# Where tanh and the feature matmuls stand in a strip of a two-layer graph network

## The chip, the core and the metric

The kernel runs on one core of one Trainium2 chip. The metric is the device time of one execution, in microseconds (us). A core has five engines that run their own instruction queues and meet only at semaphores: TensorE (PE, matmuls; PEld is its loading of weights), VectorE (DVE), ScalarE (ACT), GpSimd (POOL) and SyncE (SP, which here issues most transfers).

## The reference

Two graph layers over N = 8192 nodes with D = 64 features each and one dense weighted adjacency matrix `adj` (8192 x 8192, float32, 268 MB), each on a normalised input and with a residual:

```
h = relu(layernorm(x))
x = x + tanh([h, t] @ W1 + b1) @ W2 + b2 + adj @ (h @ B.T) - rowsum(adj) * (h @ B.T)
h = relu(layernorm(x))
x = x + relu(attention(h, adj))        # 8 heads of 8 features
```

The attention adds -1e10 * (1 - adj) to its scores. As adj holds values below 1, the largest entry of a row decides that row's softmax, and the kernel gathers the features of that neighbour alone; a general path in full exists behind a flag and is not taken here.

## The kernel before

The matrix arrives as 128 chunks of 2 MB, 8 chunks (NC) to a strip, 16 strips (S) of 512 rows (W). Chunks go through a ring of 6 slots in the core's own memory. SyncE loads a chunk into a slot as soon as TensorE (`pe_chunk`) and VectorE (`hi_done`) have finished the chunk that was there. For each chunk TensorE does `products` (8 matmuls, adj times h into `acc`) and `sums` (8 matmuls with ones, into `row_sums`), and VectorE folds the chunk into running maxima.

When a strip is complete there is work on the strip as a whole, and it is woven into the next strip. In TensorE's order (`strip`, L800), with prev the strip before: wait for `rows_copied` of prev; sums of chunks 0 and 1; `turn_maxima(prev)` (transposes for the search of the largest entry); `turn_sums(prev)` (L758), which needs the copies of acc and row_sums and the tanh output `hidden`; products 0 to 3; sums 2 to 5; `turn_h1(prev)`; products 4 to 7, the last of which sets `acc_full`; `features(prev)` (L793); sums 6 and 7; `mlp_hidden` (L750) of this strip, which sets `hid_ready`.

ScalarE runs `finish_strip(s)` (L425) once per strip: wait for `acc_full`, copy acc (L428); wait for the last `pe_chunk`, copy row_sums (L430, sets `rows_copied`); tanh of ps_hid (L417, waits for `hid_ready`); wait for turn_sums, copy its result (L433); copy h for the next strip (L422, sets `strip_h_done`); square root (L437); relu (L440); copy of the features (L442) and the issue of their store (L446). Tanh and square root need different function tables, so each comes with a table load of its own. VectorE's part for prev (search, residual, layernorm) lies between its folds.

The strip loop is written as 5 turns of 3 strips (NR, LAP), after strip 0, whose matmuls are woven with the first layernorm. The last strip is finished behind the loop, and then come a search, 64 gathers by GpSimd and 8 stores.

Around the change nothing is planned by a program: the order is that of the lines, and each engine takes its instructions in order. So an instruction that waits holds up everything behind it on its engine.

Of the kernel before, what the change touches and what calls it, by code (L numbers as in the profile page):

```python
# [53 lines left out]
def build(nc, x, adj, adj_t, w1, w1_t, b1, t_in, w2, b2, b_t, w_gat, w_gat_t, att_self, att_neigh, bias, out):  # L54
    with ExitStack() as ctx:
# [175 lines left out]
        def slot(n):  # L231
            return ring[:, (n % RING) * CB * W:(n % RING + 1) * CB * W]

        def strip_at(r, u):
            return r * LAP + u
# [4 lines left out]
        def at_slot(u, c):  # L240
            return (u * NC + c) % RING
# [139 lines left out]
        @block.scalar  # L381
        def _(act):
            act.wait_ge(pool_const, 12)

            def square(g):
                act.wait_ge(pro_centred, g + 1)
                if g >= 2:
                    act.wait_ge(pro_var, g - 1)
                act.activation(squares[g % 2][:, :], x_pb[:, g * CB:(g + 1) * CB, :].rearrange("p b d -> p (b d)"),
                               ACT.Square).then_inc(pro_squared, 1)  # L390

            def deviation(g):
                act.wait_ge(pro_var, g + 1)
                act.activation(pstat[:, 3, g * CB:(g + 1) * CB], pstat[:, 2, g * CB:(g + 1) * CB], ACT.Sqrt,
                               bias=eps[:, :], scale=1.0 / D).then_inc(pro_std, 1)

            def place(g):

                act.wait_ge(pro_turned, g + 1)
                act.copy(h_by_pair[:, 2 * g:2 * g + 2], pro_banks[g % 2].rearrange("d (f m p) -> d f m p", f=2, m=2))\  # L400
                    .then_inc(pro_h, 1)

            for g in range(NC + 2):
                if g < NC:
                    square(g)
                if g >= 2:
                    place(g - 2)
                if g < NC:
                    deviation(g)
            act.wait_ge(w_ext_ready, 1)  # L410
            for k in range(2):
                half = slice(k * D, (k + 1) * D)
                act.copy(w_ext[half, k * FA + D:(k + 1) * FA], ps_feat[half, 0, 0:2 * HEADS]).then_inc(w_ext_done, 1)

            def tanh(s):
                act.wait_ge(hid_ready, s + 1)
                act.activation(hidden[:, :], ps_hid[:, :], ACT.Tanh, bias=hid_bias[:, 3:4])\  # L417
                    .then_inc(hid_done, 1)

            def strip_h(s):  # L420

                act.copy(h_strip[:, :].rearrange("d (m q) -> d m q", q=P), h_by_m[:, :, bass.ds(s * P, P)])\  # L422
                    .then_inc(strip_h_done, 1)

            def finish_strip(s, last=False):  # L425

                act.wait_ge(acc_full, s + 1)
                act.copy(acc_sb[:, :], acc[0][:, :]).then_inc(acc_copied, 1)  # L428
                act.wait_ge(pe_chunk, s * NC + NC)
                act.copy(row_sb[:, :], row_sums[:, :]).then_inc(rows_copied, 1)  # L430
                tanh(s)
                act.wait_ge(acc_turned, s + 1)
                act.copy(acc_tq[:, :, :], ps_acc[:, :, 0:D + 1]).then_inc(acc_tq_done, 1)  # L433
                if not last:
                    strip_h(s + 1)
                act.wait_ge(var_done, s + 1)
                act.activation(stat[:, 3, :], stat[:, 2, :], ACT.Sqrt, bias=eps[:, :], scale=1.0 / D)\  # L437
                    .then_inc(std_done, 1)
                act.wait_ge(h1_turned, s + 1)
                act.activation(h1_t[:, :], (ps_hid if last else ps_turn)[:, 0:W // 2], ACT.Relu).then_inc(h1_t_done, 1)  # L440
                act.wait_ge(feat_ready, s + 1)
                act.copy(feats[:, bass.ds(s * (TB * FA), TB * FA)],  # L442
                         ps_feat[:, :, :].rearrange("q t f -> q (t f)")).then_inc(feat_done, 1)
                act.wait_ge(feat_done, s + 1)
                dst = feats_by_q[:, bass.ds(s, 1), :].rearrange("q a (k d) -> q (a k) d", d=D)
                act.dma_start(dst, feats_v[:, bass.ds(s * TB, TB), 0:D]).then_inc(feat_stored, 16)  # L446

            act.wait_ge(pro_h, NC)
            strip_h(0)
            act.wait_ge(dve_const, 4)  # L450
            with act.Fori(0, NR) as r:
                for u in range(LAP):
                    finish_strip(strip_at(r, u))
            finish_strip(S - 1, last=True)

            act.wait_ge(flag_done, 1)
            general = act.value_load(flag[0:1, 0:1], min_val=0, max_val=1)
            with act.If(general != 0):
                with act.Fori(0, NB * HEADS) as n:
                    act.wait_ge(gen_max, n + 1)  # L460
                    act.activation(ring[:, 2 * N:3 * N], ring[:, 2 * N:3 * N], ACT.Exp, bias=gap[:, 1, 0:1], accum_out=gap[:, 2, 0:1])\
                        .then_inc(gen_exp, 1)
# [258 lines left out]
        def _(pe):  # L721
# [9 lines left out]
            def arrived(r, u, c):  # L731
                pe.wait_ge(chunk_in[at_slot(u, c)], landed(r, u, c))

            def products(u, c):

                for b in range(CB):
                    at = (b % 2) * D
                    last = pe.matmul(acc[0][at:at + D, :], x_pb[:, c * CB + b, :], slot(at_slot(u, c))[:, b * W:(b + 1) * W],  # L738
                                     start=(c == 0 and b < 2), stop=(c == NC - 1 and b >= CB - 2))
                return last  # L740

            def sums(u, c):

                for b in range(CB):
                    at = (b % 4) * QUAD
                    last = pe.matmul(row_sums[at:at + QUAD, :], ones_cols[:, :], slot(at_slot(u, c))[:, b * W:(b + 1) * W],  # L746
                                     start=(c == 0 and b < 4), stop=(c == NC - 1 and b >= CB - 4))
                return last

            def mlp_hidden(s):  # L750
                pe.wait_ge(strip_h_done, s + 1)
                for k in range(2):
                    last = pe.matmul(ps_hid[:, :].rearrange("c (m k q) -> c k m q", m=2, k=2)[:, k],  # L753
                                     w1_sb[:, k * HID:(k + 1) * HID], h_strip[:, :],
                                     start=True, stop=True)
                last.then_inc(hid_ready, 1)
# [22 lines left out]
            def turn_maxima(s):  # L779
                pe.wait_ge(runmax_done, s + 1)  # L780
                for k in range(TB):
                    last = pe.transpose(ps_turn[:, k * P:(k + 1) * P], runmax[:, k * P:(k + 1) * P], ident[:, :])  # L782
                last.then_inc(runmax_turned, 1)
# [9 lines left out]
            def features(s):  # L793
                pe.wait_ge(h1_t_done, s + 1)
                for m in range(2):
                    last = pe.matmul(ps_feat[:, 2 * m:2 * m + 2, :].rearrange("q t f -> q (t f)"),  # L796
                                     h1_t[:, m * P:(m + 1) * P], w_ext[:, :], start=True, stop=True)
                last.then_inc(feat_ready, 1)

            def strip(r, u):  # L800

                prev = strip_at(r, u - 1)
                pe.wait_ge(rows_copied, strip_at(r, u))
                for c in (0, 1):
                    arrived(r, u, c)
                    sums(u, c)
                turn_maxima(prev)
                turn_sums(prev)
                for c in (0, 1):
                    products(u, c).then_inc(pe_chunk, 1)  # L810
                for c in (2, 3):
                    arrived(r, u, c)
                    products(u, c)
                for c in (2, 3):
                    sums(u, c).then_inc(pe_chunk, 1)
                for c in (4, 5):
                    arrived(r, u, c)
                    sums(u, c)
                turn_h1(prev, ps_turn)
                for c in (4, 5):  # L820
                    products(u, c).then_inc(pe_chunk, 1)
                for c in (6, 7):
                    arrived(r, u, c)
                    last = products(u, c)
                last.then_inc(acc_full, 1)
                features(prev)
                for c in (6, 7):
                    sums(u, c).then_inc(pe_chunk, 1)
                mlp_hidden(strip_at(r, u))

            pe.wait_ge(pool_const, 3)
# [104 lines left out]
```

## Time and profile before

| | |
|---|---|
| median of 3 executions | 894.07 us (893.42 to 894.64) |
| profiled execution | 894.07 us, of which the span of the profile is 892.2 us |
| PE (TensorE) busy | 764.5 us, 86% |
| DVE (VectorE) busy | 731.1 us, 82% |
| POOL (GpSimd) busy | 173.6 us, 19% |
| ACT (ScalarE) busy | 117.3 us, 13% |
| data moved by DMA | 282.23 MB, mean 316 GB/s |
| mean granted TensorE clock | 0.942 of full |

The span runs from the first to the last instruction. Up to about 75 us the first strip and the layernorm run, then 15 strips until about 788 us, then the gathers. Times in the rows are microseconds from the start of the span. A row of a timeline gives start, duration, engine, line, operation, the tiles written and read, their shapes, the count, and in brackets the idle time of the engine before it and what ended that.

### The profile page before, as it was taken

Reading aid. Unit: us, or ns where it says so; the run is one execution under the profiler, and the core shown is the slowest. Engines: PE = TensorE matmul, PEld = TensorE weight load, DVE = VectorE, ACT = ScalarE, POOL = GpSimd, SP = SyncE. Lnnn points to the kernel's source line nnn. Section 1 sums busy time; section 2 is a strip of 40 time slices with the busy share of each in tenths; the row PEclk is TensorE's granted clock in tenths of the full one; section 3 lists DMA queues with packets and bytes.
Section 4 is the critical chain, followed back from the end, with each engine's and each line's share of the span. In section 5 each row is a group of like instructions: output and inputs, shape, how many; then the busy total and the mean of one; then the engine's idle time right before and its main releaser. Section 6 shows DMA issues by size and latency. Waiting matters only on the chain.

```text
span 892.2 us, 13108 instructions
## 1 busy us (share of the span) xinstructions
PE 764.5 (86%) x5190; PEld 272.6 (31%) x5190; DVE 731.1 (82%) x958; ACT 117.3 (13%) x188; POOL 173.6 (19%) x160
## 2 busy tenths in 40 slices
PE   3979999999999999999999999999999999940000
PEld 0323333433333333334343333333333333320000
DVE  5899999999998999798989798989989999722111
ACT  2222020201111010202020201011110202020000
POOL 1000303030203030203020020303030303017775
PEclk9999999999999999999999999999999999985555
DMA  9979999989798999898989889898989998101221
GB/s 364 394 304 428 422 374 362 390 335 386 300 389 343 386 367 377 311 388 337 385 336 389 352 334 394 331 389 335 388 327 386 362 384 336 58 16 40 50 59 43
DMA packets 37307, 282.23 MB, mean 316 GB/s; under 512 B 14336, under 2 KB 18560, under 8 KB 20736
## 3 DMA queue, kind: packets, MB, share of 16 engines
q1 hardware_dynamic: 24704, 275.02, 76.4%
q0 software_dynamic: 4096, 4.20, 2.2%
q10 hardware_dynamic: 8448, 2.10, 1.1%
q8 instruction: 52, 0.85, 0.4%
q14 instruction: 7, 0.06, 0.0%
HBM read 277.10 MB, written 4.19 MB: 315 GB/s over the span
## 4 chain that ended last, share of the span: by engine, by line
PE 81%; POOL 7%; SPq 5%; issue 3%; DMA 1%; DVE 1%; ACT 1%; POOLq 0%; ACTq 0%; DVEq 0%
PE acc L738 47%; PE row_sums L746 25%; POOL ring L375 7%; SPq L269 5%; PE ps_hid L753 2%; PE ps_feat L796 1%; PE ps_xb L775 1%; PE ps_acc L768 1%; PE ps_turn L782 1%; DMA ring<-in_adj_t 1%; PE ps_acc L771 1%; PE ps_acc L773 1%; PE ps_turn L789 1%; SPq L258 0%; POOL cand L365 0%
## 5 line engine op out<-in xcount | busy, mean ns | idle before, releaser
L738 PE MATMUL acc<-ring,x_pb 128*64 128x512 f32 x2048 | 448.8, 595 | 0.0
L746 PE MATMUL row_sums<-ring,ones_cols 128*32 128x512 f32 x2048 | 235.5, 605 | 21.3 <-DMA ring<-in_adj_t 19.4
L522 DVE TENSOR_TENSOR max_lo<-max_lo,ring 128x2048 f32<-128x2048 f32 x96 | 220.6, 2298 | 16.9 <-DMA ring<-in_adj_t 16.1
L738 PEld LDWEIGHTS acc<-ring,x_pb 128*64 128x64 f32 x2048 | 144.1, 137 | 282.8 <-issue 281.0
L523 DVE TENSOR_TENSOR max_hi<-max_hi,ring 128x2048 f32<-128x2048 f32 x96 | 220.2, 2294 | 0.0
L365 POOL DMA_INDIRECT cand<-in_adj,cls_row x64 | 79.4, 1241 | 642.6 <-DVE cls_row L552 628.0
L746 PEld LDWEIGHTS row_sums<-ring,ones_cols 128*32 128x32 f32 x2048 | 62.0, 111 | 167.4 <-issue 160.7
L375 POOL DMA_INDIRECT ring<-feats_dram,best x64 | 62.6, 977 | 19.5 <-issue 19.5
L662 DVE TENSOR_TENSOR ring<-ring,bias_row 128x512 f32<-128x512 f32 x8 | 5.7, 707 | 67.3 <-DMA ring<-feats_dram,best 67.3
L356 POOL TENSOR_TENSOR x_tq<-x_tq,b_row 128x256 f32 x16 | 29.2, 1827 | 47.8 <-DMA bias_row<-in_bias 47.6
L529 DVE TENSOR_TENSOR max_lo<-max_lo,max_hi 128x2048 f32<-128x2048 f32 x16 | 36.7, 2292 | 2.0
L517 DVE TENSOR_TENSOR max_lo<-ring 128x2048 f32<-128x2048 f32 x16 | 36.7, 2292 | 1.4
L440 ACT ACTIVATE h_t<-ps_turn 128x256 f32<-128x256 f32 x15 | 5.8, 384 | 238.6 <-PE ps_turn L789 238.6
L519 DVE TENSOR_TENSOR max_hi<-ring 128x2048 f32<-128x2048 f32 x16 | 36.5, 2284 | 0.0
L442 ACT COPY feats<-ps_feat 128x320 f32 (+1 forms) x16 | 6.8, 426 | 216.4 <-PE ps_feat L796 216.4
L577 DVE TENSOR_TENSOR tmp<-ps_xb,acc_tq 128x256 f32<-128x256 f32 x16 | 6.8, 424 | 20.6 <-ACT acc_tq L433 20.6
L543 DVE MAX8 top_cls<-ps_turn 128x8 f32<-128x128 f32 x64 | 14.2, 284 | 10.1 <-PE ps_turn L782 10.1
L437 ACT ACT_TABLE_LOAD x16 | 20.5, 1283 | 0.3
L417 ACT ACT_TABLE_LOAD x16 | 20.5, 1283 | 0.3
L531 DVE TENSOR_TENSOR max_lo<-max_lo 128x1024 f32<-128x1024 f32 x16 | 19.6, 1225 | 0.5
L753 PE MATMUL ps_hid<-h_strip,w_sb 128*128 128x256 f32 x64 | 18.1, 405 | 1.6 <-ACT h_strip L422 1.6
L771 PE MATMUL ps_acc<-b_t_twice,acc_sb 128*64 128x64 f32 x256 | 16.0, 224 | 3.8 <-issue 3.8
(95 smaller groups left out, 383.7 us busy)
## 6 DMA issues: line engine op xcount, KB each, us to landing
ring<-in_adj_t SPq DMA_DIRECT2D x128, 2048.0 KB, 9.4
x_tq<-in_x SPq DMA_DIRECT2D x1, 2048.0 KB, 39.8
feats_dram<-feats ACTq DMA_DIRECT2D x16, 128.0 KB, 3.4
out<-ring SPq DMA_DIRECT2D x8, 256.0 KB, 2.2
x_pb<-in_x SPq DMA_DIRECT2D x1, 1536.0 KB, 8.3
cand<-in_adj,cls_row POOLq DMA_INDIRECT x64
ring<-feats_dram,best POOLq DMA_INDIRECT x64, 2.4
x_pb<-in_x SPq DMA_DIRECT2D x1, 512.0 KB, 5.0
```

Source lines behind the costliest of these rows:

```text
L269: sp.dma_start(dst, src).then_inc(consts_in, 16)
L356: pool.tensor_tensor(x1, x1, b2_row[:, :].unsqueeze(1).to_broadcast([P, TB, D]), ALU.add).then_inc(x_b2_done, 1)
L365: pool.indirect_dma_start(out=cand[:, k, :], out_offset=None, in_=classes, in_offset=bass.IndirectOffsetOnAxis(ap=cls_row[:, k:k + 1], axi ...
L375: pool.indirect_dma_start(out=gathered[:, t, :], out_offset=None, in_=feats_dram, in_offset=bass.IndirectOffsetOnAxis(ap=best[:, t:t + 1], ...
L517: dve.tensor_tensor(max_lo[:, :], lo, hi, ALU.max).then_inc(hi_done, 1)
L519: dve.tensor_tensor(max_hi[:, :], lo, hi, ALU.max).then_inc(hi_done, 1)
L522: dve.tensor_tensor(max_lo[:, :], max_lo[:, :], lo, ALU.max).then_inc(lo_done, 1)
L523: dve.tensor_tensor(max_hi[:, :], max_hi[:, :], hi, ALU.max).then_inc(hi_done, 1)
L529: dve.tensor_tensor(max_lo[:, :], max_lo[:, :], max_hi[:, :], ALU.max).then_inc(fold, 1)
L738: last = pe.matmul(acc[0][at:at + D, :], x_pb[:, c * CB + b, :], slot(at_slot(u, c))[:, b * W:(b + 1) * W], start=(c == 0 and b < 2), stop ...
L746: last = pe.matmul(row_sums[at:at + QUAD, :], ones_cols[:, :], slot(at_slot(u, c))[:, b * W:(b + 1) * W], start=(c == 0 and b < 4), stop=( ...
L753: last = pe.matmul(ps_hid[:, :].rearrange("c (m k q) -> c k m q", m=2, k=2)[:, k], w1_sb[:, k * HID:(k + 1) * HID], h_strip[:, :], start=T ...
```

## The change

ScalarE: tanh(s) is taken out of `finish_strip(s)`, where it stood between the copy of row_sums and the copy of turn_sums' result. It is called once for strip 0 ahead of the loop, and then for strip s + 1 directly behind `finish_strip(s)`, so ahead of the two copies of strip s + 1. TensorE: `features(prev)` moves from ahead of the sums of chunks 6 and 7 to behind them, ahead of `mlp_hidden`.

```diff
@@ finish_strip (ScalarE)
                 act.copy(acc_sb[:, :], acc[0][:, :]).then_inc(acc_copied, 1)
                 act.wait_ge(pe_chunk, s * NC + NC)
                 act.copy(row_sb[:, :], row_sums[:, :]).then_inc(rows_copied, 1)
-                tanh(s)
                 act.wait_ge(acc_turned, s + 1)
                 act.copy(acc_tq[:, :, :], ps_acc[:, :, 0:D + 1]).then_inc(acc_tq_done, 1)
@@ ScalarE's loop
             act.wait_ge(dve_const, 4)
+            tanh(0)
             with act.Fori(0, NR) as r:
                 for u in range(LAP):
                     finish_strip(strip_at(r, u))
+                    tanh(strip_at(r, u + 1))
             finish_strip(S - 1, last=True)
@@ strip (TensorE)
                 last.then_inc(acc_full, 1)
-                features(prev)
                 for c in (6, 7):
                     sums(u, c).then_inc(pe_chunk, 1)
+                features(prev)
                 mlp_hidden(strip_at(r, u))
```

## Rows read from the trace of the kernel before

**Rows 1.** The page: busy engines (part 1), chain that ended last by engine (part 4)
```profile
PE 764.5 (86%) x5190; PEld 272.6 (31%) x5190; DVE 731.1 (82%) x958; ACT 117.3 (13%) x188; POOL 173.6 (19%) x160
...
PE 81%; POOL 7%; SPq 5%; issue 3%; DMA 1%; DVE 1%; ACT 1%; POOLq 0%; ACTq 0%; DVEq 0%
```

**Rows 2.** The chain in order of time (start, duration, what), around strip boundaries
```profile
217.09 0.49 issue
...
272.15 13.88 PE acc L738 x64
...
307.29 0.74 PE ps_feat L796 x4
308.03 3.57 PE row_sums L746 x32
311.60 1.06 PE ps_hid L753 x4
312.67 3.57 PE row_sums L746 x32
...
319.01 13.88 PE acc L738 x64
```

**Rows 3.** TensorE's waits: for what, us in total, times, longest
```profile
PE row_sums L746 <- DMA ring<-in_adj_t: 19.4, 2, 14.7
```

**Rows 4.** Timeline of ScalarE at a boundary, and one row of a loop turn
```profile
308.16 0.43 ACT L442 COPY feats<-ps_feat 128x320 f32 x1 [14.33 <-PE ps_feat L796]
309.47 0.59 ACT L428 COPY acc_sb<-acc 128x512 f32<-128x512 f32 x1 [0.88 <-ACT feats L442]
311.67 0.59 ACT L430 COPY row_sb<-row_sums 128x512 f32<-128x512 f32 x1 [1.62 <-PE row_sums L746]
312.27 1.28 ACT L417 ACT_TABLE_LOAD   x1
313.57 0.69 ACT L417 ACTIVATE hidden<-ps_hid,hid_bias 128x512 f32<-128x512 f32 x1
...
356.63 0.59 ACT L428 COPY acc_sb<-acc 128x512 f32<-128x512 f32 x1 [1.19 <-issue]
```

**Rows 5.** Timeline (ScalarE) and chain (last row) at the boundary into strip 1
```profile
73.54 0.59 ACT L428 COPY acc_sb<-acc 128x512 f32<-128x512 f32 x1
74.02 0.59 ACT L430 COPY row_sb<-row_sums 128x512 f32<-128x512 f32 x1
...
74.76 5.31 PE row_sums L746 x32
```

**Rows 6.** Chain (first row) and timeline at the end of strip 15
```profile
781.61 3.62 PE row_sums L746 x32
...
787.15 0.69 ACT L417 ACTIVATE hidden<-ps_hid,hid_bias 128x512 f32<-128x512 f32 x1
787.98 0.69 PE L768 MATMUL ps_acc<-fold_rows,row_sb 128*64 128x64 f32 x16 [1.30 <-ACT hidden L417]
```

**Rows 7.** Stretches: length, PE busy (instructions), PEclk, DMA share, GB/s; then chain
```profile
53.60:57.60 4.00, 0.00 (x0) 1.00 1.01 428
57.80:61.00 3.20, 2.70 (x16) 0.50 0.97 415
...
72.10:73.60 1.50, 0.00 (x0) 1.00 0.97 415
...
74.80:78.10 3.30, 3.30 (x16) 0.50 1.02 437
...
786.70:787.90 1.20, 0.00 (x0) 1.00 0.00 0
788.00:790.20 2.20, 2.20 (x52) 1.00 0.00 0
...
58.30 3.30 PE row_sums L746 x16
```

**Rows 8.** Timeline of VectorE: the last fold of a strip's maxima
```profile
300.45 0.69 DVE L534 TENSOR_TENSOR runmax<-max_lo 128x512 f32<-128x512 f32 x1
```

## The prediction, made before the changed kernel was run

> **What bounds the kernel now.** I read the page's busy shares first, then its chain of waits, then the chain in order of time, then TensorE's waits. TensorE is busy 86% of the span and holds 81% of the chain that ended last, VectorE is busy 82% but holds 1% [rows 1]. In the chain in order of time the reader is to see that the pieces touch: between two strips features, sums 6 and 7, the MLP matmuls and the next strip's sums follow each other without a gap, and the same piece comes back after 319.01 - 272.15 = 46.86 us [rows 2]. TensorE's waits for chunks are 19.4 us in only 2 waits, both before the loop [rows 3]. So the 15 strip boundaries run at TensorE's own pace, and a microsecond of TensorE stall there is a microsecond of the kernel. ScalarE is idle most of the time (13% busy [rows 1]), but TensorE stops for it at one place: the first wait of a strip is for `rows_copied`, the copy of row_sums. Today that copy starts at 311.67, directly behind the sums, and ends at 312.26 [rows 4], while TensorE does the MLP matmuls until 312.67 [rows 2]: it is covered, with 0.4 us to spare. The table load and tanh follow behind it and are covered by the 3.57 us of sums 0 and 1 and the transposes.
>
> **The change on TensorE.** Features (0.74 us) go from ahead of sums 6 and 7 to behind them. The work is the same and nothing is removed; `pe_chunk` for chunks 6 and 7 comes 0.74 us earlier, which lets two loads start earlier, and since TensorE waits for no chunk in the loop [rows 3] I count that as nothing; the most it could give is the 0.74 us at a boundary. Features' own wait, for ScalarE's relu, was over long before.
>
> **The change on ScalarE.** The count of instructions is unchanged. But tanh(s) now stands ahead of finish_strip(s), and so ahead of both copies of strip s. It waits for `hid_ready`, which TensorE gives only with the last matmul of the strip. Behind it in ScalarE's queue stand the acc_sb copy, the row_sb copy, and through these TensorE's next strip. Ahead of it stand the feats copy and the issue of the feats store of the strip before, and these wait for features, which now come only after the sums. All that ran beside the sums is now in a row behind them. With T the end of sums 6 and 7 (311.60 today [rows 2]):
> - features 0.74 [rows 2], 0.13 until the feats copy starts (308.03 to 308.16), the copy 0.43 and 0.88 from its end to ScalarE's next instruction, in which the store is issued (308.59 to 309.47) [rows 4]: T + 2.18
> - table load to the start of tanh 1.30 (312.27 to 313.57), tanh 0.69 [rows 4]: T + 4.17. The MLP matmuls end at T + 0.74 + 1.06 = T + 1.80 [rows 2], so `hid_ready` doesn't hold tanh, ScalarE's own queue does
> - two copies, 0.48 from start to start (73.54 to 74.02) and 0.59 for the second [rows 5]: T + 5.24
> - 0.14 from the end of a ScalarE instruction to the TensorE matmul waiting for it (787.15 + 0.69 = 787.84 to 787.98) [rows 4, 6]: T + 5.38.
> TensorE itself is done at T + 1.80, so it stands still for 3.58 us. Fourteen boundaries like this (into strips 2 to 15): 50.1 us.
>
> The boundary into strip 1 has no features or store ahead of tanh(0). The table load would start at 73.54 and be over at 74.8; the MLP matmuls end at 74.76 [rows 5]; 0.14, tanh 0.69, copies 1.07 and 0.14 give 76.8, a stall of 2.0 us. The end: the first of turn_sums comes today at 787.98, with the sums over at 781.61 + 3.57 = 785.18, that is T + 2.80 [rows 6]; it would be T + 5.38, 2.6 us later, and the serial tail hangs on it (787.98 ended a wait for hidden [rows 6]). At the four loop turns in between ScalarE's acc_sb copy comes 1.19 instead of 0.88 us after the feats copy [rows 4], +0.3 each, and TensorE's own loop turn of 0.49 us [rows 2] disappears in the stall: 4 x (0.31 - 0.49) = -0.7. Sum of the waiting: 50.1 + 2.0 + 2.6 - 0.7 = 54.0 us.
>
> **Table load.** The load at L417 is the largest piece that enters the row, so I looked for a second cost of it. The load starts 0.01 us behind the row_sb copy, and tanh starts 0.02 us behind the load [rows 4]: 1.30 is all. The Trainium skill (ScalarE: Activation LUTs, What ACT_TABLE_LOAD costs) gives the load about 1283 ns and a drain of about 1380 ns beside it for each switch. By the row the term is 1.30 a boundary, by the page it would be some 1.4 more, about 20 us over the kernel; the trace agrees with the load's length and shows no drain, so the row decides.
>
> **The clock.** The stall doesn't only cost itself. TensorE's granted clock is at its full level (2.4 GHz) all through the loop today, and falls to half (1.2 GHz) after pauses elsewhere. It stood still from 53.6 at the latest until 58.30, 4.7 us, and from 57.8 on had 0.50; it stood still for only some 1.6 us around 72.1 to 73.6, and from 74.8 to 78.1 it had 0.50. A pause of 1.3 us before 787.98 was not followed by a fall [rows 6, 7]. The new pause of 3.58 us lies between the two that were. Price: the 32 matmuls of sums 0 and 1 took 5.31 us in the half stretch [rows 5] against 3.57 [rows 2], +1.74; in the other, 16 took 3.30 [rows 7] against half of 3.57, +1.5. Both ends for one boundary are 0 (as after 1.3 us) and about 2.5 (half clock lasting longer because the pause is longer); I take 1.6, the middle of the two measured ones, as they are the nearest rows. Fifteen boundaries: 24 us, and 1 us for the small matmuls behind the last one. Half clock also stretches the transposes that VectorE waits for, but VectorE is then ahead of a slower TensorE: it has runmax ready at 301.14, and TensorE transposes it only after the sums that start at 312.67 [rows 2, 8].
>
> **Sum.** The profiled execution took 894.07 us with a span of 892.2, and is itself the median of the three. 892.2 + 54.0 + 25 + 1.9 outside the span = 973 us, 8.8% slower.
>
> **Rivals.**
> - The clock holds. The waits are as above, but no fall follows. For it: the pause of 1.3 us without a fall, and that the loop is dense on both sides; against it: a shorter pause of 1.65 us had one. 892.2 + 54.0 + 1.9 = 948 us.
> - The table load slips out of the row. A load stands ahead of its function's wait, so if it were placed or executed beside earlier idle time (before the feats copy), 1.30 us goes at each boundary: 973 - 15 x 1.3 = 954. Against it: at L417 it starts only when the copy ahead of it is done [rows 4].
> - The load costs twice. If a switch held ScalarE for a second stretch as long as the load, 15 x 1.28 = 19 us more: 992. The page named above would have it so. No row speaks for it.
> - The other side: chunks pace the strips. If loading set the 46.86 us, the stall would use time that TensorE has to spend waiting anyway, sums 6 and 7 would free their slots 0.74 us earlier, and the loop turns would vanish (4 x 0.49 = 2 us): 892, not slower. It decides from the point where TensorE waits at least 3.6 us a strip for chunks. The DMA share is near 1.00 in busy stretches, which speaks for it, but in the loop TensorE waits 0 for chunks [rows 3, 7].
>
> **How the numbers follow.** Forecast 973: 0.78. Clock holds, 948: 0.10. Load out of the row, 954: 0.05. Load twice, 992: 0.02. Chunks pace the strips: 0.05, of which 0.02 within 0.2% (what a measurement of this kernel can tell from no change) and 0.02 faster, the rest slower by little. The range must hold the unknown price of the clock: none gives 948, 2.5 at each of 15 boundaries gives 948 + 38 = 986. So 946 to 986, which takes in two of the rivals and leaves out about one in ten. Slower 0.96, same 0.02, faster 0.02.
>
> **What would show it.** TensorE waiting for row_sb at L746 15 times, about 3.6 us each, where it now hardly waits. ScalarE's order behind the feats copy: table load, tanh, acc_sb, row_sb, back to back. The first sums of a strip at 5.3 us instead of 3.57 in most strips, and a granted clock below 1 in the slices of the loop. A strip of 46.86 + 3.6 + 1.6 = 52.1 us. TensorE waiting for chunks, or sums at 3.57 throughout, would prove me wrong, as would a wait for row_sb of 2.3 us (load slipped) or 4.9 (load twice).

## The result, and the profile after

The changed kernel takes 970.9 us (median of 4 runs, 969.36 to 972.8) against 893.75 us before in the same comparison: ratio 1.0866, 95% interval 1.0841 to 1.0892, 8.7% slower. The profiled execution took 970.7 us with a span of 968.9 us, 76.7 us longer than the 892.2 us of before. The prediction was 973 us, slower.

The page of the changed kernel: busy engines, TensorE's granted clock in 40 slices (tenths), the chain by engine, and the group of sums (busy, mean ns, idle before it). They answer to [rows 1].

```profile
PE 791.0 (82%) x5190; PEld 278.1 (29%) x5190; DVE 731.3 (75%) x958; ACT 114.1 (12%) x188; POOL 174.0 (18%) x160
...
PEclk9988999899999989999989999999999998985555
...
PE 76%; POOL 7%; SPq 5%; issue 5%; ACT 4%; ACTq 1%; DMA 1%; DVE 1%; POOLq 0%; DVEq 0%
...
L747 PE MATMUL row_sums<-ring,ones_cols 128*32 128x512 f32 x2048 | 264.2, 666 | 73.2 <-ACT row_sb L430 53.8
```

ScalarE, which held 1% of the chain before and its queue 0%, now holds 4% and its queue 1%. The busy times of VectorE and GpSimd are unchanged to half a microsecond. The same 2048 matmul records of sums cost 28.7 us more busy time than before (235.5 us), and an idle time of 53.8 us with a named releaser stands in front of them.

TensorE's waits in the changed kernel (for what, us in total, times, longest), to be read against [rows 3]:

```profile
PE row_sums L747 <- ACT row_sb L430: 53.8, 15, 3.7
PE row_sums L747 <- DMA ring<-in_adj_t: 19.4, 2, 14.3
...
PE ps_acc L769 <- ACT row_sb L430: 3.1, 1, 3.1
```

The wait for chunks is what it was. New are 15 waits for the row_sb copy: 3.16 us at the boundary into strip 1, 3.56 to 3.72 at the other fourteen (50.6 us). One boundary, from the chain in order of time (start, duration, what), answering to [rows 2]:

```profile
330.05 3.57 PE row_sums L747 x32
333.62 0.75 PE ps_feat L797 x4
...
334.48 0.43 ACT feats L441
...
335.11 0.57 ACTq L445
...
335.90 1.17 issue
337.07 0.69 ACT hidden L417
337.76 0.48 ACT acc_sb L428
338.24 0.50 ACT row_sb L430
338.73 0.12 issue
338.85 6.49 PE row_sums L747 x32
```

The sums end at T = 333.62. After the feature matmuls the chain leaves TensorE and goes through ScalarE's queue: feats copy, store, table load (inside the 1.17 of "issue"), tanh, two copies. It comes back at 338.85, T + 5.23. Before, this stretch was on TensorE alone. The same boundary in the timelines of ScalarE and TensorE (start, duration, line, idle before):

```profile
335.78 1.28 ACT L417 ACT_TABLE_LOAD   x1 [0.87 <-ACT feats L441]
337.07 0.69 ACT L417 ACTIVATE hidden<-ps_hid,hid_bias 128x512 f32<-128x512 f32 x1
337.66 0.58 ACT L428 COPY acc_sb<-acc 128x512 f32<-128x512 f32 x1
338.13 0.60 ACT L430 COPY row_sb<-row_sums 128x512 f32<-128x512 f32 x1
...
334.19 1.03 PE L754 MATMUL ps_hid<-h_strip,w_sb 128*128 128x256 f32 x4
338.85 6.49 PE L747 MATMUL row_sums<-ring,ones_cols 128*32 128x512 f32 x32 [3.63 <-ACT row_sb L430]
```

And its granted clock in these stretches (length, PE busy, PEclk, DMA share, GB/s), answering to [rows 7]:

```profile
333.60:335.20 1.60, 1.60 (x11) 1.00 0.59 205
335.30:338.80 3.50, 0.00 (x0) 0.86 0.98 417
338.90:341.50 2.60, 2.60 (x16) 0.50 1.03 435
...
345.30:348.00 2.70, 2.70 (x60) 1.00 0.00 0
```

The clock is at 2.4 GHz before the pause, falls towards its end, and TensorE comes back at 1.2 GHz. At this boundary the first sums of the strip take 6.49 us, at others 5.34 or 5.09, instead of 3.57.

Where the 76.7 us are, read from three points of both chains (first products of strip 1, first products of strip 15, end of the span): 82.85 to 85.92 is 3.1 us; 82.85 to 745.73 is 662.9 us before, and 85.92 to 819.16 is 733.2 us after, 70.3 us over 14 boundaries, 5.0 each; the end from there on is 146.5 us before and 149.7 us after, 3.3 us.

### The profile page after: what moved, and what is told of

It reads as the page before. It is cut to its first block, busy times and chain, and to the rows that moved or that the text cites. A ratio compares the mean times of both kernels' runs of the same rounds, so it can differ in the third digit from the quotient of the medians.

```text
span 968.9 us, 13114 instructions
## 1 busy us (share of the span) xinstructions
PE 791.0 (82%) x5190; PEld 278.1 (29%) x5190; DVE 731.3 (75%) x958; ACT 114.1 (12%) x188; POOL 174.0 (18%) x160
## 4 chain that ended last, share of the span: by engine, by line
PE 76%; POOL 7%; SPq 5%; issue 5%; ACT 4%; ACTq 1%; DMA 1%; DVE 1%; POOLq 0%; DVEq 0%
PE acc L739 44%; PE row_sums L747 26%; POOL ring L375 6%; SPq L269 4%; PE ps_feat L797 1%; ACT hidden L417 1%; PE ps_xb L776 1%; ACTq L445 1%; PE ps_acc L769 1%; PE ps_turn L783 1%; DMA ring<-in_adj_t 1%; ACT row_sb L430 1%; PE ps_acc L774 1%; PE ps_acc L772 1%; ACT acc_sb L428 1%
## 5 line engine op out<-in xcount | busy, mean ns | idle before, releaser
L747 PE MATMUL row_sums<-ring,ones_cols 128*32 128x512 f32 x2048 | 264.2, 666 | 73.2 <-ACT row_sb L430 53.8
L747 PEld LDWEIGHTS row_sums<-ring,ones_cols 128*32 128x32 f32 x2048 | 67.1, 120 | 252.0 <-issue 226.7
L417 ACT ACT_TABLE_LOAD x16 | 20.5, 1283 | 14.6 <-ACT feats L441 12.2
L432 ACT COPY acc_tq<-ps_acc 128x260 f32<-128x260 f32 x16 | 6.0, 376 | 132.6 <-PE ps_xb L776 132.6
L436 ACT ACT_TABLE_LOAD x16 | 20.5, 1283 | 0.3
```

## The experiments

The theory: each boundary pays for what stands in ScalarE's queue between the last sums and the row_sb copy, less what TensorE does meanwhile, and then once more because the clock has fallen. Rivals: only one of the two moves costs; the table load costs twice; the slow sums have another cause than the clock. The spans below are those of profiled executions, to be set against 892.2 (before) and 968.9 us (after).

### The move of tanh alone

```diff
-                tanh(s)                              # in finish_strip
+            tanh(0)                                  # ahead of the loop
+                    tanh(strip_at(r, u + 1))         # behind finish_strip
```

> Only the move of tanh; features stay ahead of sums 6 and 7. The feats copy and the store then run beside the sums again, the table load too, and only tanh and the two copies are left behind the MLP matmuls: 0.14 + 0.69 + 1.07 + 0.14 = 2.04 us of stall at each of 15 boundaries, 0.3 us at the end, 2 us back from the loop turns: 29 us. If every such pause brings the clock down (theory: any pause from 1.6 us on does), 15 x 1.7 = 26 more, a span of 947 us; if the clock falls at two boundaries in three, some 938; if a pause has to be longer than 2 us to bring it down, 921. Rival that tanh is harmless and only the feature matmuls cost: 892.

Measured: 922.5 us, ratio 1.0328 (1.0302 to 1.0355), span 920.6. TensorE waits 28.2 us for row_sb in 15 waits: 3.2 at the first boundary, 1.8 at each of the others. ScalarE at a boundary (timeline; sums 6 and 7 end at 614.94):

```profile
612.79 1.28 ACT L417 ACT_TABLE_LOAD   x1 [0.87 <-ACT feats L441]
616.03 0.69 ACT L417 ACTIVATE hidden<-ps_hid,hid_bias 128x512 f32<-128x512 f32 x1 [1.97 <-PE ps_hid L754]
616.62 0.58 ACT L428 COPY acc_sb<-acc 128x512 f32<-128x512 f32 x1
617.09 0.60 ACT L430 COPY row_sb<-row_sums 128x512 f32<-128x512 f32 x1
```

The table load is hidden again (612.79 to 614.07, while the sums still run), tanh waits for the MLP matmuls and the copies wait for tanh. The waits are 1.8 us instead of the 2.04 expected, except for the first. The clock mostly held: of the 14 first sums of strips 2 to 15 in the chain only 3 are slow (5.34), the other 11 take 3.64.

### The move of the feature matmuls alone

```diff
-                features(prev)
                 for c in (6, 7):
                     sums(u, c).then_inc(pe_chunk, 1)
+                features(prev)
```

> Only the move of the feature matmuls; tanh stays behind the row_sb copy. Features, feats copy, store issue and the two copies are in a row behind the sums: T + 2.18 + 1.07 + 0.14 = T + 3.39, TensorE's own work is over at T + 1.80, so 1.6 us of stall at each of 14 boundaries, none at the first, 2.6 at the end, -0.7 for the loop turns: 24 us, a span of 916. With a fall of the clock at a part of the boundaries up to 940. If the waits of the two parts are one sum, e1 and e2 together lose what the full change loses in waits (2.0 + 1.6 = 3.6 a boundary). Rival that this part costs nothing because the row_sb copy needs no features: 892.

Measured: 916.25 us, ratio 1.0248 (1.0218 to 1.0278), span 915.0. TensorE waits 25.8 us for row_sb in 14 waits, 1.8 each; 2 of the 14 first sums are slow. ScalarE at a boundary (timeline; the sums end at 609.52):

```profile
610.39 0.43 ACT L442 COPY feats<-ps_feat 128x320 f32 x1 [17.90 <-PE ps_feat L796]
611.02 0.57 ACTq L446 DMA_DIRECT2D feats_dram<-feats  x1
611.70 0.59 ACT L428 COPY acc_sb<-acc 128x512 f32<-128x512 f32 x1 [0.88 <-ACT feats L442]
612.18 0.59 ACT L430 COPY row_sb<-row_sums 128x512 f32<-128x512 f32 x1
```

A move of 0.74 us of matmuls drags ScalarE's acc_sb copy behind the last sums: T + 3.38 (612.90), as expected. Both rivals that one move is harmless fall. The waits of the two parts add up: 28.2 + 25.8 = 54.0 against 53.8 in the full change. The times don't: 28.4 + 22.8 = 51.2 us of span against 76.7. The sums' busy time tells why: 241.5 and 238.7 us alone, that is +6.0 and +3.2, but +28.7 together. Two pauses of 1.8 us seldom bring the clock down; one of 3.6 us always does. (The rest of the difference is that each part alone already takes the loop-turn pauses away, see below.)

### The full change without the switch of tables

```diff
-                act.activation(hidden[:, :], ps_hid[:, :], ACT.Tanh, bias=hid_bias[:, 3:4])\
+                act.activation(hidden[:, :], ps_hid[:, :], ACT.Relu, bias=hid_bias[:, 3:4])\
```

> The full change with relu in the place of tanh, so the hidden layer is computed without tanh: no switch of function tables is left in a strip. Theory (a load costs its 1.28 us and nothing more): the stall falls from 3.63 to 2.3 us, the span from 968.9 by 14 x 1.3 + 1.3 = 19.5 to 949, a little less if the clock falls at fewer boundaries. Rival (a switch costs a drain of about the same length besides): the span falls by 39 to 930. Rival (the load is hidden): 969.

This kernel leaves out the tanh, so its output is not the reference's; it serves for its time alone. Measured: 938.46 us, ratio 1.0502 (1.0475 to 1.0528), span 937.1. Between the two numbers expected, so the total doesn't decide; the boundary does. Chain in order of time:

```profile
624.52 3.57 PE row_sums L747 x32
...
630.27 0.08 ACT hidden L417
...
632.04 1.04 PE row_sums L747 x5
```

The sums end at 628.09 and TensorE is back at 632.04, T + 3.95, against T + 5.23 with the load: 1.28 us, the length of one load and nothing besides. The waits fell from 53.8 + 3.1 to 34.7 + 1.8, by 20.4 us. The rest of the 31.8 us is the clock: the sums' busy time fell by 9.9 us (264.2 to 254.3), since at pauses of 2.3 to 2.4 us 11 of 14 first sums are slow instead of 14, and none is over 5.34. I had counted that as "a little".

### The full change with the pause filled

```diff
+                for _ in range(4):
+                    pe.matmul(acc[1][0:QUAD, :], ones_cols[:, :], x_pb[:, 0:CB, :].rearrange("p b d -> p (b d)"),
+                              start=True, stop=True)
                 pe.wait_ge(rows_copied, strip_at(r, u))
```

> The full change, and at the start of each strip, ahead of TensorE's wait for rows_copied, 4 matmuls whose result nobody reads (ones times x_pb, 128 x 512, 3.4 us of TensorE). They fill the pause without shortening it. Theory (the sums behind the pause are slow because the clock fell after it): sums 0 and 1 back to 3.57 us, granted clock 1 all through the loop, a span of about 892 + 54 = 946 us, that is faster than the full change by 23 us although TensorE does more. Rival (the sums are slow because of something that starts with the strip, ScalarE's reads or the loads): 969 as before, and sums still at 5 to 6.5 us.

Measured: 941.54 us, ratio 1.054 (1.0514 to 1.0567), span 938.4. Chain of waits in order of time at a boundary, and the page's row of the clock:

```profile
578.20 0.86 PE ps_hid L754 x4
579.06 3.55 PE acc L805 x8
582.61 0.01 issue
582.62 3.64 PE row_sums L747 x32
```

```profile
PEclk9999999999999999999999999999999999985555
```

The boundary is as long as in the full change (the next sums start at T + 5.16, with T = 577.46), TensorE does 55.9 us more of useless work, and the kernel is 29 us faster: behind the filled pause the sums take 3.64 us. So the slow sums are the clock's, and not ScalarE's reads or the loads, which are the same here. By this run the clock's share of the full change is 968.9 - 938.4 = 30.5 us; the pause at the end of strip 15 isn't filled, and turn_sums behind it still takes 3.3 us instead of 2.3. The Trainium skill (TensorE: Matmul & The Clock Gate, HAM oscillation) describes a kernel in which a wait in every tile makes each next tile start at the slow clock; the rows of the changed kernel agree (14 of 14 first sums slow), and with the wait filled none is slow. Of the waits of 1.8 us below, which also stand at every boundary, only few were followed by slow sums.

What these runs say of pause and clock, in strips 2 to 15:

| kernel | pause, mean us | slow first sums | sums busy over before, us |
|---|---|---|---|
| features alone | 1.84 | 2 of 14 | 3.2 |
| tanh alone | 1.79 | 3 of 14 | 6.0 |
| full, no table switch | 2.34 | 11 of 14 | 18.8 |
| full | 3.62 | 14 of 14 | 28.7 |
| full, filled | 0 | 0 | -0.7 |

The length of the pause doesn't settle it alone, and the falls are not scattered. Without the switch of tables the fast first sums are every fourth (at 280.09, 481.46 and 682.83 us), with tanh alone the slow ones are every second from 518.70 on (then 617.81 and 716.93), and in the full change 5.1, 6.49 and 5.34 us follow each other in this order from strip 2 to strip 15, at pauses of 3.56 to 3.72. What else decides is open.

### Both moves put where they cost nothing

The strip's MLP matmuls stand behind sums 2 and 3, tanh behind the square root, the copies ahead of the feats copy, and features behind sums 6 and 7, so that they cover the row_sb copy. The diff is against the changed kernel and is shortened.

```diff
@@ ScalarE, finish_strip; the two copies are a function of their own
+                if not last:
+                    tanh(s + 1)                      # behind the square root
                 act.wait_ge(h1_turned, s + 1)
...
+                if not last:
+                    copies(s + 1)                    # behind relu, ahead of the feats copy
                 act.wait_ge(feat_ready, s + 1)
@@ TensorE, strip
+                mlp_hidden(strip_at(r, u))           # behind sums 2 and 3
...
                 for c in (6, 7):
                     sums(u, c).then_inc(pe_chunk, 1)
                 features(prev)
-                mlp_hidden(strip_at(r, u))
```

> The aim of both moves without the row of waits: mlp_hidden of a strip stands behind sums 2 and 3 of that strip and tanh behind the square root, so both are over long before the boundary; the two copies stand on ScalarE ahead of the feats copy and store, and features behind sums 6 and 7 cover the row_sb copy. Theory (only what stands between the last sums and the row_sb copy in ScalarE's queue counts): features end at T + 0.74, the row_sb copy at T + 0.66, + 0.14, so 0.1 us of stall at a boundary, 1 us in all, no fall of the clock in the loop, and 1.4 us back at the end, where turn_sums no longer waits for tanh: a span of 892, within 0.2% of before. Rival (features behind the sums cost by themselves, as their matmuls and the copies meet at the boundary): 15 x 0.5 us and more, 900.

Measured: 896.58 us (median of 11 runs, 893.18 to 899.13), ratio 1.0031 (1.0018 to 1.0043): 0.3% slower than before, where I expected within 0.2%. Chain at a boundary, chain at the end of strip 15, and two of TensorE's waits:

```profile
601.65 0.74 PE ps_feat L804 x4
602.39 0.04 issue
...
791.67 0.74 PE ps_feat L804 x4
792.41 0.44 PE ps_turn L790 x4
792.85 0.61 PE ps_acc L776 x16
...
PE row_sums L754 <- issue: 4.7, 4, 2.3
PE ps_acc L779 <- issue: 4.3, 4, 2.2
```

The boundary holds: 0.04 us and no slow first sums in the loop. The rival falls: features behind the sums cost nothing if no copy has to wait behind them. At the end turn_sums starts 1.18 us after the sums instead of 2.80. What I hadn't counted is the pauses of the loop turns, 4.7 + 4.3 = 9.0 us here against 1.9 + 3.8 before; the profiled execution (899.13 us) is the longest of the eleven, so this is their size in that one alone. A strip between turns is also some 0.2 us longer (575.62 to 622.73 is 47.11 us against 46.86). It is so without loop turns too (47.03 in the last kernel below); the cause is open.

### The loop turns

```diff
-LAP = 3
+LAP = 15
```

> The kernel before with the 15 strips written out (one turn of 15 in place of 5 turns of 3). In every slowed kernel the pauses of the loop turns (1.9 us ahead of sums, 3.8 us in turn_sums, 4 each) were gone, as if hidden by the stall. Theory (they come from the turn itself): gone here without a stall, a span of 886.5 us, 0.6% faster. Rival (they come from fetching instructions, whether in a loop or not): 892 or more, and issue pauses at other places.

Measured: 886.63 us (884.94 to 887.38), ratio 0.9917 (0.9902 to 0.9933), span 885.4: 0.8% faster than before. TensorE's waits ahead of sums and in turn_sums, complete:

```profile
PE row_sums L746 <- DMA ring<-in_adj_t: 21.5, 2, 13.7
...
PE ps_acc L768 <- ACT hidden L417: 1.3, 1, 1.3
```

No pause put down to "issue" is left, and the span is 6.8 us shorter. The pauses were 5.7 us; but by the chain of before the four strips with a turn take 48.72, 48.75, 48.61 and 48.20 us instead of 46.86, which is 6.8 us more in all, and here every strip takes 46.86. They come from the turn of the loop. The kernel computes the same and is the fastest but for the next one, which is its equal.

The order of the strip from the section before and LAP = 15 together:

> The order of the mid-strip kernel with the strips written out. If both hold and add, 892 - 5.7 = 886 us of span, and 885 if the shorter end of the last strip shows; rival as for the two alone.

Measured: 886.5 us (885.97 to 887.52), ratio 0.9923 (0.9909 to 0.9937), span 884.6. The two don't add anything to each other that can be measured: the order of the strip, once no copy waits, is worth nothing, the loop turns are worth 0.8%.

## Why the prediction was right, and where its steps missed

- **What bounds the kernel.** As read: a microsecond of TensorE pause at a boundary is a microsecond of time. Waits for chunks stayed at 19.4 us, so the rival that chunks pace the strips is out. The sum closes: on the mean the first sums start at T + 5.22 instead of T + 1.80 and take 2.1 us more, at 14 boundaries 77.2 us; less 6.8 for the loop turns it is 70.4, where the chains differ by 70.3.
- **The row in ScalarE's queue.** Predicted T + 5.38, measured T + 5.23. The acc_sb copy starts 0.59 us after tanh's start (337.07 to 337.66 in the timeline), not 0.69: consecutive ScalarE operations overlap by 0.1, as I had counted for the two copies but not for tanh. Against it TensorE's own work ends at T + 1.60 and not T + 1.80, since the MLP matmuls behind features take 0.86 us in the chain (as in the filled kernel) and not 1.06. The two misses cancel: a pause of 3.63 us against 3.58, and 50.6 us at fourteen boundaries against 50.1.
- **The first boundary.** Predicted 2.0 us, measured 3.16. The prediction let the table load run from 73.54, beside the MLP matmuls. It ran behind them instead (chain of the changed kernel; the load is in the "issue"):

```profile
73.02 1.12 PE ps_hid L754 x4
...
74.49 1.01 issue
75.50 0.69 ACT hidden L417
...
77.29 5.86 PE row_sums L747 x32
```

  In ScalarE's timeline the load starts at 74.21, after the matmuls end at 74.14. Tanh alone shows the same pause (3.2 us), and without the load it is 1.9. In the loop of tanh alone the load starts ahead of the MLP matmuls; why that of tanh(0) does not is open.
- **The end.** Predicted 2.6 us more, measured 1.8 (turn_sums waits 3.1 us instead of 1.3). The prediction compared T + 5.38 with T + 2.80, but the two T are not the same moment: with features behind the sums, T itself comes 0.74 us earlier. Its own terms give 1.8. The misses at the first boundary and at the end nearly cancel: waits of 50.6 + 3.2 + 1.8 = 55.6 us against 50.1 + 2.0 + 2.6 = 54.7, by luck.
- **The two moves.** Tanh alone 2.0 us a boundary by the same terms, measured 1.8; features alone 1.6, measured 1.8.
- **Table load.** One load is 1.28 us in the row, with no second cost. The figure of the Trainium skill (ScalarE: Activation LUTs, What ACT_TABLE_LOAD costs) for the load, about 1283 ns, agrees with the 1.28 us here; the drain of about 1380 ns that it adds is not in this trace, neither beside the load nor when the load is taken away (T + 5.23 to T + 3.95).
- **The clock.** The mechanism was right, its size too small: 1.6 us a boundary, 24 us, and 1 us at the end, was predicted. Of the 14 first sums in strips 2 to 15, 5 took 6.48 or more, 4 took 5.34 and 5 took 5.09 to 5.12, on the mean 5.66 us against 3.57, so 2.1 each and 29 us; with 0.6 at the first boundary (5.86 against 5.31) and 1.4 at the end (turn_sums takes 3.7 us instead of 2.3) it is 31. The filled kernel gives 30.5. I took the price from the two slow stretches of before, which had cost 1.5 and 1.74 us; behind 3.6 us of pause a slow stretch can cover nearly all of the first sums (6.49 is most of twice 3.57), and that case was in my range but not in my price.
- **The loop turns.** Mis-sized the other way. I let only the 0.49 us ahead of the first sums vanish. The 1.07 us in turn_sums vanished too: no wait put down to "issue" is left there, of 3.8 us before. That a stall gives TensorE's queue time to get ahead of its matmuls would explain it, but no run tests that. The turns gave back 6.8 us where I counted 2.0, and with the shorter MLP matmuls (0.2 us at 14 boundaries, 3 us) it covers the 6 us that the clock cost more. The 1.2 us that I added for ScalarE's own turns didn't show: the pauses at the loop turns are 3.63 us, like others.

So 973 against 970.9 is closer than its terms: waits 54.7 for 55.6, clock 25 for 31, given back 0.7 (2.0 less 1.2 for ScalarE's turns) for about 10. That the clock and what was given back missed by some 6 and 9 us in opposite directions is luck; the row in ScalarE's queue at the fourteen boundaries is not.

## What to carry to other kernels

When an instruction is moved up a queue that waits, list what stands between the last event and the one copy that the busiest engine waits for; the profile of before gives each term from start to start, and a change that moves nothing but order can cost 9%. A move of matmuls on one engine moves the copies that wait for them on another, also past a copy that is urgent. Pauses of the matmul engine don't add: short ones mostly cost their length, longer ones cost more than half of it again in clock, so that two harmless-looking waits must not be put behind each other.

## What the runs showed of the hardware that I had not expected

- Pauses of 1.7 to 2.1 us brought TensorE's clock down at 5 of 28 boundaries, of 2.3 to 2.4 us at 11 of 14, of 3.6 us at all 14. A pause of given length has no fixed price, and the slow boundaries come in a regular order.
- 55.9 us of matmuls whose result nobody reads, put into the pauses, made the kernel 29 us faster (970.9 to 941.5).
- A turn of the loop costs TensorE 1.3 to 1.9 us, most of it in two pauses (in the kernel before a strip with a turn takes up to 48.75 us, 319.01 to 367.76 in the chain, where 46.86 is usual). The second pause starts 4.8 us after the end of the first (359.90 to 364.74), and where TensorE stalls ahead of them, as in the full change, neither is seen.
